# First attention stage: projection, transposes and PSUM copies redistributed over the head steps

**Profiler page.** One profiled execution on the slowest core, in us unless ns is written; L12 is line 12 of the kernel. 1 busy time (PEld: TensorE's weight loads), 2 busy tenths in 40 slices (PEclk: granted clock), 3 DMA queues, 4 the chain that ended last, 5 costly groups with the idle time before them and its releaser, 6 DMA issues. The chain is left out here.

```text
span 1202.8 us, 22508 instructions
## 1 busy us (share of the span) xinstructions
PE 986.5 (82%) x6744; PEld 620.2 (52%) x6744; DVE 701.7 (58%) x1581; ACT 457.6 (38%) x864; POOL 452.7 (38%) x591
## 2 busy tenths in 40 slices
PE   1588888888886778488862779999999598999998
PEld 1244444444435335377752557776677373375567
DVE  5477788878844865555555567777776434212210
ACT  1056666666664222133320335554554322201100
POOL 0645454545300101367738577777762100000000
PEclk9589999999997865699995889999999867999999
DMA  4601101010002022399983533444430000000001
GB/s 134 228 20 29 34 21 36 18 36 23 16 20 79 19 87 56 92 289 277 281 238 101 195 87 91 87 90 81 87 69 12 0 1 1 1 17 1 18 1 35
DMA packets 80395, 90.41 MB, mean 75 GB/s; under 512 B 20284, under 2 KB 73301, under 8 KB 79861
## 3 DMA queue, kind: packets, MB, share of 16 engines
q1 hardware_dynamic: 57493, 51.95, 13.8%
q0 software_dynamic: 9216, 25.18, 9.5%
q10 hardware_dynamic: 13632, 12.59, 3.1%
HBM read 67.85 MB, written 19.47 MB: 73 GB/s over the span
## 5 line engine op out<-in xcount | busy, mean ns | idle before, releaser
L714 DVE TENSOR_REDUCE a_top<-a_mx 128x2 f32<-128x512 f32 x256 | 170.3, 684 | 45.2 <-PE a_mx L480 43.5
L634 ACT ACTIVATE a_prob<-a_sc 128x512 f32<-128x512 f32 x256 | 151.5, 602 | 100.7 <-PE a_sc L489 100.1
L1881 POOL DMA_INDIRECT b_rows<-d_y,b_ix x128 | 134.8, 1053 | 52.6 <-issue 36.9
L489 PE MATMUL a_sc<-a_qkT 50*128 50x256 bf16 x512 | 95.6, 279 | 15.4 <-DVE a_top L714 13.1
L480 PE MATMUL a_mx<-a_qkT 48*128 48x256 bf16 x512 | 98.8, 286 | 10.8 <-DVE a_qkT L706 8.3
L2110 PE MATMUL f_ph<-f_xT,constants 128*128 128x512 f32 x208 | 105.4, 640 | 0.8 <-ACT f_hT L2165 0.8
L2127 PE MATMUL f_po<-constants,f_hT 128*128 128x256 f32 x416 | 90.9, 379 | 0.0
L2165 ACT ACTIVATE f_hT<-f_ph 128x512 f32<-128x512 f32 x52 | 30.9, 597 | 150.1 <-PE f_ph L2110 150.1
L2127 PEld LDWEIGHTS f_po<-constants,f_hT 128*128 128x128 f32 x416 | 78.4, 189 | 12.0 <-issue 0.7
L542 PE MATMUL a_pv<-a_prob,a_va 128*32 128x256 f32 x1024 | 80.0, 397 | 2.3 <-ACT a_prob L634 0.8
L1710 PE MATMUL b_pb<-b_qc,constants 96*128 96x128 f32 x512 | 71.4, 298 | 9.8 <-DVE b_qr L1982 6.0
(11 more groups left out here) (264 smaller groups left out, 1919.7 us busy)
## 6 DMA issues: line engine op xcount, KB each, us to landing
e_gu<-in_gu SPq DMA_DIRECT2D x64, 176.0 KB
d_y<-e_y ACTq DMA_DIRECT2D x64, 128.0 KB
e_dn<-in_dn SPq DMA_DIRECT2D x64, 88.0 KB
constants<-in_w SPq DMA_DIRECT2D x2, 1664.0 KB
ln_x<-in_x SPq DMA_DIRECT2D x4, 512.0 KB
a_xn<-x_all SPq DMA_DIRECT2D x16, 128.0 KB
a_cx<-in_ctx SPq DMA_DIRECT2D x16, 128.0 KB
constants<-in_wo SPq DMA_DIRECT2D x1, 2048.0 KB
```

Source lines behind the costliest of these rows:

```text
L489: mm = pe.matmul(sc[h % 2][:, c, :], t[rows, 1, h // 2, c, :], t[rows, 0, h // 2, :, :], start=True, stop=True)
L634: act.activation(prob[h % NPROB][:], sc[h % 2][:], ACT.Exp, scale=float(HD0) ** -0.5).then_inc(exp_done, 1)
L714: dve.tensor_reduce(top[tl.par][:, h // 2, h % 2, :], mx[h % 2][:], AX.X, ALU.max).then_inc(max_done, 1)
L1881: pool.indirect_dma_start(rows[tl.par][:, k, :], None, y_in, bass.IndirectOffsetOnAxis(ap=ix[tl.par][:, k:k + 1], axis=0), bounds_check=NO ...
```

**Timings so far.**

- median of three runs: 1206.06 us
- profiled execution: 1204.67 us
- its span: 1202.8 us
- exponentials of this stage, first to last start: 62.2 to 357.6 us
- TensorE matmul busy over the whole span: 986.5 us (82%)
- VectorE busy over the whole span: 701.7 us (58%)
- ScalarE busy over the whole span: 457.6 us (38%)
- granted TensorE clock, 100 to 330 us: 1.00

**Reference program.**

```python
q = _proj(Wq, bq, x); k = _proj(Wk, bk, c); v = _proj(Wv, bv, c)
...                                   # split into 8 heads
q = _rope(q, d_rope); k = _rope(k, d_rope)
scores = jnp.einsum('bhqd,bhkd->bhqk', q, k) / jnp.sqrt(jnp.float32(kc))
p_attn = jax.nn.softmax(scores, axis=-1)
out = jnp.einsum('bhqk,bhkd->bhqd', p_attn, v)
...
return _proj(Wo, bo, out)
```

**Change tried.** The projection of a tile is issued in two halves, in steps 7 and 8 in place of both in step 7, and VectorE adds the bias to them after steps 8 and 9 in place of both after step 8. Each group of eight transposes of queries or keys is issued as two groups of four in neighbouring steps. The transposes of the first half of the keys move from step 13 to steps 10 and 11, those of the queries from step 14 to steps 13 and 14. On VectorE the copy of these queries moves from after the maximum of step 14 to the end of step 15, behind the division of the second quad of heads, which stays in step 15; the division follows a transpose that moves on TensorE from step 14 to step 15. The transpose of the finished heads moves from step 7 to 6 on TensorE and its copy from step 8 to 7 on ScalarE; the product with the output weights stays in step 9. Other copies and value products move by one to three steps. No instruction of arithmetic is added or removed.

```diff
@@ TensorE
-            def project(tl):
+            def project(tl, c):
...
-                for c in range(2):
-                    pos = slice(c * P, (c + 1) * P)
-                    pe.matmul(ma[c][:, 0:P], xn[tl.par][:, pos], wq[:], start=True, stop=True)
-                    pe.matmul(ma[c][:, P:3 * P], cx[tl.par][:, pos], wkv[:], start=True, stop=True
-                              ).then_inc(proj, 1)
+                pos = slice(c * P, (c + 1) * P)
+                pe.matmul(ma[c][:, 0:P], xn[tl.par][:, pos], wq[:], start=True, stop=True)
+                pe.matmul(ma[c][:, P:3 * P], cx[tl.par][:, pos], wkv[:], start=True, stop=True
+                          ).then_inc(proj, 1)
-            def turn(tl, n, a, turned):
+            def turn(tl, n, a, part, turned):
...
-                for j in range(4):
+                for j in range(2 * part, 2 * part + 2):
...
                 for i in range(BH):
-                    if tl.inside() and i == 12:
-                        weigh(tl, 1, 1)
                     scores(tl, nxt, i)
                     if nxt.inside():
-                        if i == 0:
-                            turn_queries(nxt, 1)
-                        if i == 1:
-                            turn_keys(nxt, 1)
+                        if i in (0, 1):
+                            turn_queries(nxt, 1, i)
+                        if i in (3, 4):
+                            turn_keys(nxt, 1, i - 3)
                         if i == 10:
                             turn_neg(nxt, 0)
                     if last.inside():
-                        if i == 1:
-                            weigh(last, 3, 0)
-                        if i == 2:
-                            weigh(last, 3, 1)
-                            turn_quad(last, 2)
-                        if i == 5:
-                            turn_quad(last, 3)
-                        if i == 7:
+                        if i in (1, 2):
+                            weigh(last, 3, i - 1)
+                        if i in (3, 4):
+                            turn_quad(last, i - 1)
+                        if i == 6:
                             turn_heads(last)
                         if i == 9:
                             project_out(last)
                     if tl.inside():
                         if i == 2:
                             turn_neg(tl, 1)
-                        if i in (5, 11, 13):
-                            weigh(tl, (5, 11, 13).index(i), 0)
-                        if i in (6, 14):
-                            weigh(tl, (6, 12, 14).index(i), 1)
-                        if i in (9, 14):
-                            turn_quad(tl, (9, 14).index(i))
-                    if i == 7 and next3.inside():
-                        project(next3)
+                        if i in (5, 6):
+                            weigh(tl, 0, i - 5)
+                        if i in (11, 12):
+                            weigh(tl, 1, i - 11)
+                        if i in (13, 14):
+                            weigh(tl, 2, i - 13)
+                        if i in (9, 15):
+                            turn_quad(tl, (9, 15).index(i))
+                    if i in (7, 8) and next3.inside():
+                        project(next3, i - 7)
                     if next2.inside():
-                        if i == 13:
-                            turn_keys(next2, 0)
-                        if i == 14:
-                            turn_queries(next2, 0)
+                        if i in (10, 11):
+                            turn_keys(next2, 0, i - 10)
+                        if i in (13, 14):
+                            turn_queries(next2, 0, i - 13)
@@ ScalarE
-                    if h == 2 and nxt.inside():
-                        turned_keys(nxt, 1)
                     if h == 3 and last.inside():
                         sums(last, 3)
-                    if h == 7 and tl.inside():
+                    if h == 5 and nxt.inside():
+                        turned_keys(nxt, 1)
+                    if h == 7 and last.inside():
+                        turned_heads(last)
+                    if h == 8 and tl.inside():
                         sums(tl, 0)
-                    if h == 8 and last.inside():
-                        turned_heads(last)
...
-                    if h == 12 and tl.inside():
+                    if h == 12 and next2.inside():
+                        turned_keys(next2, 0)
+                    if h == 13 and tl.inside():
                         sums(tl, 1)
-                    if h == 13 and next2.inside():
-                        turned_keys(next2, 0)
@@ VectorE
                     if nxt.inside():
                         maxima(nxt, i)
-                    if i == 1 and nxt.inside():
+                    if i == 2 and nxt.inside():
                         turned_queries(nxt, 1)
-                    if i == 3 and last.inside():
+                    if i == 4 and last.inside():
                         divide(last, 2)
-                    if i == 6 and last.inside():
+                    if i == 5 and last.inside():
                         divide(last, 3)
-                    if i == 8 and next3.inside():
-                        projections(next3)
-                    if i in (10, 15) and tl.inside():
-                        divide(tl, (10, 15).index(i))
-                    if i == 14 and next2.inside():
+                    if i in (8, 9) and next3.inside():
+                        projections(next3, i - 8)
+                    if i == 10 and tl.inside():
+                        divide(tl, 0)
+                    if i == 15 and tl.inside():
+                        divide(tl, 1)
+                    if i == 15 and next2.inside():
                         turned_queries(next2, 0)
```

More of the change, by code:

```diff
@@ L412, in _ @@
             pe.wait_ge(ready, 10)
-            def project(tl):
[L416 to L419, removed]
-                if tl.after(2):
[L421 to L424, removed]
-                for c in range(2):
-                    pos = slice(c * P, (c + 1) * P)
-                    pe.matmul(ma[c][:, 0:P], xn[tl.par][:, pos], wq[:], start=True, stop=True)
-                    pe.matmul(ma[c][:, P:3 * P], cx[tl.par][:, pos], wkv[:], start=True, stop=True
-                              ).then_inc(proj, 1)
-            def turn(tl, n, a, turned):
+            def project(tl, c):
+                if c == 0:
+                    pe.wait_ge(xn_in_s[tl.par], tl.half * 16 + 16)
+                    pe.wait_ge(cx_in_s[tl.par], tl.half * 16 + 16)
+                    if isinstance(tl.t, int) and tl.t == 1:
+                        pe.wait_ge(proj_out, 2)
+                    if tl.after(3):
+                        pe.wait_ge(neg_out, tl.times(2, -4))
+                if tl.after(2):
+                    pe.wait_ge(q_out if c == 0 else k_out, tl.times(2, -2))
+                pos = slice(c * P, (c + 1) * P)
[3 more added lines that the diff above has]
+            def turn(tl, n, a, part, turned):
                 out = ma[a][:].bitcast(BF16).rearrange("p (j t) -> p j t", t=P)
-                for j in range(4):
+                for j in range(2 * part, 2 * part + 2):
                     for c in range(2):
@@ L438, in turn, with turn_queries @@
                                           identb[:])
-                mm.then_inc(turned, 1)
-            def turn_queries(tl, n):
-                if n == 0:
+                if part == 1:
+                    mm.then_inc(turned, 1)
+            def turn_queries(tl, n, part):
+                if part == 0 and n == 0:
                     pe.wait_ge(split, tl.times(1, 1))
@@ L446, in turn_queries, with turn_keys @@
                         pe.wait_ge(neg_out, tl.times(2, -1))
-                else:
+                elif part == 0:
                     pe.wait_ge(q_out, tl.times(2, 1))
-                turn(tl, n, 0, turned_q)
-            def turn_keys(tl, n):
-                if n == 0:
+                turn(tl, n, 0, part, turned_q)
+            def turn_keys(tl, n, part):
+                if part == 0 and n == 0:
                     pe.wait_ge(split, tl.times(1, 1))
@@ L456, in turn_keys @@
                         pe.wait_ge(proj_out, tl.times(2, 4))
-                else:
+                elif part == 0:
                     pe.wait_ge(k_out, tl.times(2, 1))
-                turn(tl, n, 1, turned_k)
+                turn(tl, n, 1, part, turned_k)
             def wait_for_maxima(tl, i):
@@ L592, in period @@
                             turn_neg(tl, 1)
-                        if i in (5, 11, 13):
-                            weigh(tl, (5, 11, 13).index(i), 0)
-                        if i in (6, 14):
-                            weigh(tl, (6, 12, 14).index(i), 1)
-                        if i in (9, 14):
-                            turn_quad(tl, (9, 14).index(i))
-                    if i == 7 and next3.inside():
-                        project(next3)
-                    if next2.inside():
```

(49 more changed lines are left out.)

**Effect.** The kernel now needs 3.6% more time.

The changed kernel took 1251.8 us, the median of four runs (1244.09 to 1253.24), beside 1207.62 us for the kernel before: a ratio of 1.0355, 95% interval 1.0304 to 1.0405. It is slower by 44 us.

A forecast was written before the change was run, and what follows sets the result against it. It took the unevenness of the steps, with neither engine full, to bound the stage. Gains of 1.3 us less 0.5 us lost make 0.8 us a period, about 13 us in 16 periods: 1193 us, range 1176 to 1209 us.

The forecast's parts named there:

- the wait for the second copy: Step 2, TensorE behind VectorE's copy of the second half of the queries: no wait counted, so no loss.
- the clock: Whole stage: TensorE's granted clock read as 1.00 before the change, and no loss from a lower one counted.
- The gain of the even spread: Each period: halved projection and earlier copy of turned heads remove waits, about 1.3 us gained.
- projecting in halves: VectorE's 1.48 us wait behind the whole projection: half is largely covered by a maximum, 0.9 us gained a period.
- copying the turned heads one step earlier: TensorE's 0.7 us wait for this copy should go; 0.4 us counted a period, as part falls into the same stall.
- The price of the first copy: Period boundary: TensorE waits longer than 0.54 us for the query copy; VectorE stays busy, so 0.5 us lost a period.
- the forecast's opposite case: TensorE's boundary and step 6 division waits in full: 1.4 us a period against 0.9 gained, 1214 us; chance of slower 0.16.

**Why the prediction was wrong.**

The stage works through its 16 tiles in periods, one for each tile, with 16 head steps in each. The main cause of the slower time is that two copies of transposed queries by VectorE were moved to a later place: the one of the first half behind the last maximum and a division of a period, the other from step 1 to step 2. These two moves alone took the kernel before to 1250.2 us, and the changed kernel without these two took 1189.75 us. In the changed kernel each makes TensorE wait once in a period, and after these waits its granted clock falls from 1.00 to 0.50 in most periods. The mean clock from 100 to 320 us was 0.80, where it had been 1.00.

Two steps of the forecast failed: it put the wait for the second copy at nothing, and it took the clock as unchanged. The other two held nearly as they were forecast.

**The gain of the even spread came nearly in full.** The forecast counted 1.3 us a period, 21 us in 16 periods, from projecting in halves and from copying the turned heads one step earlier. With only the two query copies back in their old places, a period took 18.11 us in place of 19.19 us, and the changed kernel ran 16 us faster than before. The longest wait of VectorE for scores fell from 1.5 to 0.7 us, and the wait of the output product for the turned heads, 0.7 us a period before, was gone.

**The price of the first copy held, at an unchanged clock.** The forecast saw that TensorE would wait longer for the copy behind the last maximum, and counted 0.5 us a period as lost, because VectorE stays busy meanwhile. With this copy alone late in the changed order, TensorE's wait was 1.50 us, where it is 0.17 us with the copy early, and a period in which the clock stayed at 1.00 took 18.56 us in place of 18.11 us. In the order of the kernel before, the same move made the wait 1.86 us in place of 0.54 us and cost all of the difference, 1.3 us a period. So a busy VectorE made up for most of the wait only where the work was spread. Of the two waits in the forecast's opposite case, that of TensorE for a division in step 6 did not come: it had been 0.3 us a period before, and it was there in one period of seven after the change.

**The wait in step 2 was put at nothing.** The transposed maxima of step 2 are written into the same PSUM bank from which VectorE copies the second half of the queries. A copy one step later holds up TensorE there for 0.84 us. The forecast counted waits for data alone, not this wait for a bank. With both copies late, a period at full clock takes 19.6 us, 1.0 us more than with the first alone late. So even at full clock a period is 0.4 us longer than the 19.19 us of the kernel before, where the forecast had it 0.8 us shorter.

**The clock was taken as given.** Every term of the forecast, and its opposite case of 1214 us too, was a wait that costs its own length or less, at a clock of 1.00. This is the larger miss. With the boundary wait of the changed kernel filled by seven matmuls whose result nobody reads, and the first scores of a period as late as in the changed kernel, the clock stayed at 1.00, a period took 19.65 us and the time was 1220.0 us. The changed kernel's ten periods from 103.05 to 328.09 us took 22.5 us each. So about 30 of the 44 us are the clock, and what the forecast could have held by its own kind of sum is the rest, about 13 us, on the slower side. The share of the clock may be larger still: in the profiled executions the filled run was at half clock from 68.5 to 86 us, where the changed kernel was so only up to 72.5 us.

The two late copies do not add up. Beside the 1189.75 us with both copies early, the first copy late costs 25 us (1214.93 us), the second 10 us (1200.03 us), and both 62 us. In the changed order with the first alone late, the stretches at half clock last 3 to 4 us after a boundary; with the second alone, the mean clock is 0.99; with both, they last 7 to 17 us. The Trainium skill, TensorE: Matmul & The Clock Gate, section "A second HAM failure mode: psum-queue depth-cycling", tells of a kernel whose TensorE idles briefly but often between groups of matmuls, so that its clock swings between the two levels. The trace of the changed kernel agrees, with 0.50 and 1.00 in turn within a period.

What stays open is why the order of the kernel before kept its mean clock at 0.99 with a boundary wait of 1.86 us, when the changed order lost it after most waits of 1.50 us. Even in one order the length of the wait does not decide: two of the changed kernel's eleven periods begin with the same 1.50 us and keep the clock at 1.00. The runs do not show what in the work around a wait makes the difference.

**What to carry to other kernels.**

When items are moved in a program-ordered schedule, look for each moved copy at what is behind it on its own engine and at every writer of the buffer that it frees; one position later can put it on the way of the first matmul of the next period. A wait of TensorE is not priced by its length alone: read the granted clock by period, because the work after the waits may run at half speed: in the changed order, two waits 4 to 5 us apart went with 7 to 17 us at half clock, where either alone went with about 4 us at most. And test a large reordering in parts: here 44 us of loss hid a gain of 16 us, and two lines of the change made the difference. Periods with and without a loss of clock, compared within one run, show what the waits cost and what the clock costs.

**What the runs showed of the hardware.**

The granted clock fell in a stage where TensorE waited for no longer than 1.5 us at a time, in two places of each period, and was busy for 36.32 of 40 us by the profile. With the boundary wait of 1.50 us alone, once in about 20 us, it still fell in nine of twelve periods. A high busy share is no sign of a healthy clock here: at half clock the same matmuls count as longer busy (346 matmuls in those 36.32 us, where 384 took 34.16 us before). Matmuls whose result nobody reads, 1.73 us of them in the place of the wait, were worth 32 us of the changed kernel's time: the clock stayed at 1.00, and a period took the 19.6 us that it takes in the changed kernel where the clock does not fall.
